# A graph-attention kernel: another order of the steps behind its last panel

### What does this kernel compute?

```python
# layer 0: attention of 4 heads, over the neighbours and the node itself
Wh = (x @ W0.T).reshape(n, 4, 32)
e = leaky_relu(score_l[:, :, None] + score_r.T[None], 0.2)   # score_l, score_r: Wh times a_l, a_r
alpha = softmax(where(A + eye > 0, e, -inf))
x = layernorm(x + elu(alpha @ Wh))
# layer 1: normalised aggregation
A2 = A + 2 * eye; dis = rsqrt(A2.sum(1))
x = layernorm(x + relu((A2 * dis[:, None] * dis[None, :]) @ x @ W1.T + b))
```

### What does the change do?

In turn 8 VectorE makes panel 7's remaining selects first; then panel 6's attend and norm run in turn beside panel 7's scores and weights, and judge (the flag's parts) comes last. ScalarE takes panel 6's root_var behind the exponential of panel 7's scores. TensorE runs 4 warming products instead of 14 ahead of turn_best, and the flag's sum moves behind the loop. In every panel's find, the reading of the firsts comes ahead of match_replace instead of behind it, with one more yield.

```diff
@@ -488,6 +488,7 @@
 
             def keep_warm(n):
 
+                pe.wait_ge(words_copied, 2 * PANELS)
                 for _ in range(n):
                     nc.tensor.matmul(ps_words[:, 0:2, :].rearrange("p j w -> p (j w)"), lhsT=ones_w[:],
                                      rhs=row_data[:].rearrange("p t s -> p (t s)")[:, 0:BANK], start=True,
@@ -536,11 +537,7 @@
                     turn_starts(q)
                     pack(q + 1, 4)
                 if q == PANELS:
-                    pe.wait_ge(bad_ready, 1)
-                    nc.tensor.matmul(ps_first[0:1, 0:1], lhsT=bad_row[:], rhs=cst[:, C_ROWS:C_ROWS + 1], start=True,
-                                     stop=True).then_inc(bad_summed, 1)
-                    pe.wait_ge(words_copied, 2 * PANELS)
-                    keep_warm(14)
+                    keep_warm(4)
                 if 1 <= q <= PANELS:
                     turn_best(q - 1)
                 if q < PANELS:
@@ -554,6 +551,9 @@
                     keep_warm(4)
                 if 1 <= q <= PANELS:
                     add_up(q - 1)
+            pe.wait_ge(bad_ready, 1)
+            nc.tensor.matmul(ps_first[0:1, 0:1], lhsT=bad_row[:], rhs=cst[:, C_ROWS:C_ROWS + 1], start=True,
+                             stop=True).then_inc(bad_summed, 1)
 
             def lin(q):
 
@@ -689,7 +689,8 @@
                     nc.scalar.activation(edge_data[:, q % 2, :, :], edge_out, ACT.Copy).then_inc(edges_saved, 1)
                 if q >= 2:
                     elu_exp(q - 2)
-                    root_var(q - 2)
+                    if q != PANELS:
+                        root_var(q - 2)
                 if q < PANELS:
 
                     act.wait_ge(starts_turned, q + 1)
@@ -700,6 +701,8 @@
                 if 1 <= q <= PANELS:
                     act.wait_ge(score_ready, q)
                     nc.scalar.activation(prob[:], score[:], ACT.Exp).then_inc(score_exp, 1)
+                if q == PANELS:
+                    root_var(q - 2)
                 if q + 1 < PANELS:
                     words(q + 1)
                 if q >= 2:
@@ -850,16 +853,17 @@
                 every = [all_keys[:, j, :, :].rearrange("p l s -> p (l s)") for j in range(TILES)]
                 mark(*(nc.vector.max(keys[:, j, 0:8], every[j]) for j in range(TILES)))
                 yield
-                settle()
-                gated()
-                mark(*(nc.vector.match_replace(rest_keys[:, j, :], keys[:, j, 0:8], every[j], 0.0)
-                       for j in range(TILES)))
                 dve.wait_ge(first_done, q + 1)
                 a = ps_first[:, 0:TILES]
                 nc.vector.scalar_tensor_tensor(out=off_middle[:], in0=a, scalar=-2.0, in1=degree[:, of(q)],
                                                op0=ALU.mult, op1=ALU.subtract).then_inc(middle_ready, 1)
                 mark(nc.vector.tensor_copy(row_data[:, of(q), FIRST], a),
                      nc.vector.tensor_copy(first[:, of(q)], a))
+                settle()
+                gated()
+                mark(*(nc.vector.match_replace(rest_keys[:, j, :], keys[:, j, 0:8], every[j], 0.0)
+                       for j in range(TILES)))
+                yield
                 settle()
                 gated()
                 mark(*(nc.vector.max(keys[:, j, 8:16], rest_keys[:, j, :]) for j in range(TILES)))
@@ -1078,11 +1082,12 @@
                     alternate(index(q))
                     chosen = selects(q)
                     alternate(normed, scored, later(5, some(chosen, 4)))
+                elif q == PANELS:
+                    alternate(chosen)
+                    alternate(in_turn(attend(q - 2), later(3, normed)), later(2, scored))
+                    judge()
                 else:
-                    alternate(attend(q - 2), chosen)
-                    if q == PANELS:
-                        judge()
-                    alternate(normed, scored)
+                    alternate(in_turn(attend(q - 2), normed))
             dve.wait_ge(bad_summed, 1)
             nc.vector.tensor_copy(flag[:], ps_first[0:1, 0:1]).then_inc(flag_set, 1)
 
```

### What did one profiled run look like?

The page is one execution under the profiler, slowest core; times in us unless marked ns, Lnnn a source line. Parts: engine busy times, 40 slices in busy tenths (PEclk is TensorE's granted clock), DMA queues, the critical chain, the costliest instruction groups (busy, mean ns, idle before and its releaser), DMA issues.

```text
span 368.1 us, 6452 instructions
## 1 busy us (share of the span) xinstructions
PE 213.1 (58%) x2248; PEld 174.0 (47%) x2248; DVE 217.9 (59%) x1094; ACT 121.8 (33%) x301; POOL 140.5 (38%) x148
## 2 busy tenths in 40 slices
PE   6681243357676667756677345733576959676530
PEld 2671141246575556746666244332255737445320
DVE  0220844759999999899999976557032664541230
ACT  3140231321273532634525360226023423332220
POOL 0000036073270633606235071003777777777400
PEclk9995555557556585575656756895697898999955
DMA  6999999999999999999993021000123232323201
GB/s 209 430 402 421 421 424 402 422 409 380 410 406 412 398 394 409 396 409 419 407 391 92 2 76 23 1 28 35 50 50 87 79 80 53 85 78 85 65 0 35
DMA packets 21768, 86.25 MB, mean 234 GB/s; under 512 B 4066, under 2 KB 8675, under 8 KB 13539
## 3 DMA queue, kind: packets, MB, share of 16 engines
q1 hardware_dynamic: 9938, 69.44, 46.2%
q0 software_dynamic: 4608, 9.74, 9.7%
q10 hardware_dynamic: 7186, 6.62, 5.2%
HBM read 79.36 MB, written 6.42 MB: 233 GB/s over the span
## 4 chain that ended last, share of the span: by engine, by line
DMA 41%; DVE 19%; POOL 19%; issue 8%; PE 6%; ACT 4%; SPq 1%; POOLq 0%; DVEq 0%; ACTq 0%
DMA s_ring<-adj_cols 39%; POOL s_ring L375 19%; PE s_ps_att L484 3%; DVE s_select L334 2%; PE s_ps_words L492 1%; DVE s_top L811 1%; DMA s_ring<-scaled_rows,s_all_idx 1%; ACT s_sign L632 1%; DVE s_att L1016 1%; DVE s_spread L888 1%; DVE s_gathered L984 1%; DVE s_att L1008 1%; DVE s_stats L1035 1%; DVE s_att L1013 1%; DVE s_att_exp L1026 1%
## 5 line engine op out<-in xcount | busy, mean ns | idle before, releaser
L364 POOL DMA_INDIRECT s_gathered<-table_rows,s_all_idx x72 | 69.8, 970 | 152.2 <-DVE s_all_idx L918 132.7
L375 POOL DMA_INDIRECT s_ring<-scaled_rows,s_all_idx x72 | 70.5, 979 | 53.0 <-DMA scaled_rows<-s_scaled 31.3
L484 PE MATMUL s_ps_att<-s_gathered,s_select 128*128 128x136 f32 x240 | 46.3, 377 | 6.4 <-DVE s_gathered L984 6.3
L401 PE MATMUL s_ps_words<-s_pack_w,s_ring 128*128 128x8 bf16 x1024 | 35.2, 168 | 23.5 <-DMA s_ring<-adj_cols 23.4
L484 PEld LDWEIGHTS s_ps_att<-s_gathered,s_select 128*128 128x128 f32 x240 | 44.9, 282 | 7.1 <-DVE s_select L334 5.5
L401 PEld LDWEIGHTS s_ps_words<-s_pack_w,s_ring 128*128 128x128 bf16 x1024 | 31.8, 103 | 30.1 <-DMA s_ring<-adj_cols 26.4
L584 PE MATMUL s_ps_att<-s_ring 128*128 128x256 f32 (+1 forms) x144 | 32.2, 374 | 23.4 <-DMA s_ring<-scaled_rows,s_all_idx 23.4
L1104 DVE SCALAR_TENSOR_TENSOR s_att<-s_ps_seg,s_dis,s_bias_sb 128x128 f32<-128x128 f32 x32 | 9.0, 343 | 57.3 <-PE s_ps_seg L563 57.3
L584 PEld LDWEIGHTS s_ps_att<-s_ring 128*128 128x128 f32 x144 | 25.6, 204 | 32.4 <-DMA s_ring<-scaled_rows,s_all_idx 29.6
L641 ACT ACTIVATE s_distance<-s_cst,s_off_middle 128x512 f16<-128x512 f32 (+1 forms) x32 | 19.6, 683 | 43.3 <-DVE s_off_middle L859 43.3
L429 PE MATMUL s_ps_edge<-s_row_data,s_spread 128*128 128x26 bf16 x120 | 10.6, 183 | 32.4 <-DVE s_spread L888 32.4
(11 more groups left out here) (168 smaller groups left out, 448.6 us busy)
## 6 DMA issues: line engine op xcount, KB each, us to landing
s_ring<-adj_cols SPq DMA_DIRECT2D x64, 1024.0 KB, 8.7
table_rows<-s_table ACTq DMA_DIRECT2D x4, 544.0 KB, 17.5
s_x_t<-x_cols SPq DMA_DIRECT2D x4, 512.0 KB, 8.2
scaled_rows<-s_scaled ACTq DMA_DIRECT2D x8, 256.0 KB, 5.3
out<-s_result ACTq DMA_DIRECT2D x8, 256.0 KB, 2.4
s_gathered<-table_rows,s_all_idx POOLq DMA_INDIRECT x72
s_ring<-scaled_rows,s_all_idx POOLq DMA_INDIRECT x72, 2.5
s_cst<-consts SPq DMA_DIRECT2D x1, 212.5 KB, 2.7
```

Source lines behind the costliest of these rows:

```text
L364: pool.indirect_dma_start(out=gathered[:, half, c, :], out_offset=None, in_=table_rows, in_offset=bass.IndirectOffsetOnAxis(ap=all_idx[:, ...
L375: pool.indirect_dma_start(out=rows2[:, q, c, :], out_offset=None, in_=scaled_rows, in_offset=bass.IndirectOffsetOnAxis(ap=all_idx[:, q, c: ...
L401: ins = nc.tensor.matmul(ps_words[:, j, w:w + BWORDS], lhsT=values[:, b, j * P:(j + 1) * P, 1], rhs=pack_w[:], start=False, stop=True, ski ...
L484: ins = nc.tensor.matmul(att_out[:, j // 2, j % 2, :], lhsT=select_cols(half, c, j), rhs=gathered[:, half, c, :], start=(c == WINDOW[j][0] ...
```

### How long did it take before?

| what | value |
|---|---|
| median of 3 runs | 367.19 us (365.66 to 367.28) |
| profiled execution | 370.15 us, span in its trace 368.1 us |
| busy share of the span | TensorE 58%, VectorE 59%, ScalarE 33%, GpSimd 38% |
| chain that ended last, by line | adjacency transfers 39%, second-stage gathers (L375) 19% |
| granted TensorE clock, 215 to 220 us | 0.50 |
| the same, 220 to 225, 225 to 230, 230 to 235 us | 0.68, 0.67, 0.65 |

### What was predicted before the run?

A chain of small dependent steps, no engine full, bounds the kernel; its end moves with panel 7's sum. That sum starts 6.1 us earlier, loses 2.6 us to the clock, ends 3.5 us sooner: 363.6 us, range 361.0 to 365.6.

### What happened to the run time?

Run time went down by 0.91%.

The kernel takes 363.83 us after the change (median of 6 runs, 362.56 to 364.12) against 367.24 us before (6 runs, 365.66 to 367.77): 3.4 us less, a ratio of 0.9909 with a 95% interval of 0.9886 to 0.9932. The span in the profiled execution went from 368.1 to 362.1 us; the profiled execution of before was one of 370.15 us, 3 us over its median, so the traces are compared stretch by stretch and not by their spans.

A forecast was written before the change was run, and what follows sets the result against it.

The forecast's parts named there:

- the score step: Panel 7's first score step on VectorE, behind three steps of attend, would come at about 226.1 us instead of 229.04.
- the clock: Panel 7's sum on TensorE, after four products and idle time, would begin at half clock: 2.6 us back.
- From the score step to the sum: Panel 7's distance to its weighted sum would be panel 6's 6.19 us instead of 9.39, without warming in the way.
- the small parts: Judge and the flag sum go into waits; firsts some 0.8 us earlier were to give nothing.
- the earlier firsts: Firsts come some 0.8 us earlier, but VectorE runs through that stretch without idling: nothing gained.
- The prediction's second reason: In earlier panels the adjacency transfers set the pace, so the firsts coming some 0.8 us earlier give nothing.
- The slower end: Panel 7's whole sum at half clock, 7.4 us, and its gathered rows 3 us late: about 368 us; chance slower 0.04.

### Why was the prediction right?

**The outcome and its cause.** The change made the kernel 3.4 us faster because panel 7's weighted sum on TensorE begins 6.2 us earlier, counted from the end of panel 6's, and loses 2.4 us of that to TensorE's lower clock. Turn 8, the stretch from panel 6's attend to panel 7's, took 17.93 us before and 14.13 us after. All behind it, 11.7 us to the first gather of the second stage and 91.2 us of gathers issued one by one by GpSimd, kept its length and moved with it. The prediction had these terms: 2.9 us at the score step, 3.2 us from there to the sum, 2.6 us back by the clock; they measured 3.1, 3.1 and 2.4. That its 363.6 us lie within 0.3 us of the measured 363.83 is luck in part: the interval of the ratio allows a gain of 2.5 to 4.2 us.

**The score step, 3.1 us.** The prediction put panel 7's score step, the first step of its scores on VectorE, 1.9 us behind panel 6's sum instead of 4.8, as VectorE works in its written order and the step no longer stands behind the last step of attend, judge (the parts of the flag) and a step of the moments. It came 1.73 us behind panel 6's first attend step, 4.79 us before. The prediction did not name panel 7's remaining selects, which stood between the steps of attend before, busy for 1.5 us, and now run during panel 6's sum. Neither of the two kernels that kept VectorE's old order, one with 4 products alone and one with the flag's sum alone moved, gained this part: both still had 4.79 us. The Trainium skill's page "TensorE: Matmul & The Clock Gate" (section "Architectural detail: the array is 16× 32×32, not 1× 128×128") says that VectorE's and ScalarE's queues are strictly first in, first out; the 4.79 us agree with it.

**From the score step to the sum, 3.1 us.** The prediction took the same distance of panel 6, 6.19 us, where nothing waited for a product, in place of 9.39 us. It was 6.27 us. The prediction named the 14 warming products (matmuls whose result nobody reads) as what stood in the way, and put the flag's sum among the small parts; the runs showed that this sum was the reason. The products stood there because the flag's sum ahead of them on TensorE waited for judge on VectorE until 228.58 us, and they then ran at half clock for the most part. With the flag's sum moved behind the loop alone, and all 14 products kept, the distance was 5.56 us; with 4 products alone, 5.79 us. Either cure takes the same wait away: alone they shorten the distance by 3.8 and 3.6 us, and the whole change, which has both beside the new order, by 3.1. In the new order the 14 products would still hold the sum back by 1.2 us: with all of the change but the fewer products the distance was 7.47 us, and turn 8 took 14.34 us. The 6.27 us are longer than the 5.56 in part because steps of panel 6's norm now stand between those of panel 7's weights: three of these, from the shift to the score, span 1.43 us from the first start to the last after the change, and 0.46 us with the flag's sum alone moved.

**The clock, 2.4 us back.** The prediction expected panel 7's sum to begin at half clock, behind four products and idle time, and to take the 6.34 us of panel 6's instead of 3.71. It took 6.09 us, with a granted clock of 0.50 from 230 to 235 us; the clock had fallen shortly before 230 us, in a pause of 2.8 us on TensorE. Twelve products instead of four in that pause, and nothing else, brought the sum to 3.64 us at a granted clock of 1.00, and the kernel to 360.37 us, 5.9 us under the kernel before beside it: this term is the clock's. The products did not hold the clock up: it fell while they ran, and was full again as the sum began. In the kernel before the clock had come back in the same way while the 14 products ran: 0.50 from 227 to 233 us, 1.00 from 233.5 us on, the sum at 238.43 us. The same page of the Trainium skill (section "HAM oscillation — how this bites in real kernels") says that waits between bursts of matmuls send the array back to half clock. The trace agrees in that the clock fell in a pause, but this pause, 2.8 us, is shorter than the waits of the page's example, and in the kernel with twelve products the clock fell with TensorE at work. The size of this term is less sure than the others: over the runs, sums that began in the lower clock took 4.64 to 6.27 us, by when the full clock came back, and panel 6's sum took 5.33 to 6.54 us in three kernels that are the same up to its end. That the term came within 0.3 us of its forecast is luck too.

**The small parts.** The prediction gave nothing for the earlier firsts (the places at which the neighbours of each row begin, from which VectorE makes the offsets for its spread), and that held as far as the runs can tell: put back to their old place they left the kernel 3.9 us under the kernel before beside it and turn 8 at 14.11 us. The offsets came 0.9 us later there, but the first spread came 10.07 us behind the words, 10.16 us with the firsts early, since VectorE has other work in between. The prediction's second reason, that in earlier panels the adjacency transfers set the pace, holds only in part: the chain of waits of the profiled execution before has 39% of its span in these transfers and runs through VectorE from about 150 us on, while the one after has 53%. That is not shown to be the firsts' doing: over the runs with the old place of the firsts the share is 21% to 53%. The slower end that the prediction priced, panel 7's gathered rows landing 3 us late, did not come: the score step follows a step of attend on VectorE without a gap. One part of the change the prediction did not name and no run tested alone: ScalarE's order. In the trace after, the exponential of panel 7's scores ran at 229.78 us, while root_var, which waits for panel 6's moments, ended at 231.62 us; in the old order the exponential would have stood behind it, some 1.8 us later by an estimate from these two times.

### What carries over to other kernels?

Where a program ends in a last, partly filled turn, read what each engine's order puts ahead of the step that the others wait for: here a check whose result is needed only at the end held a queue that fed the critical chain. Price two cures of one wait together and not one by one, as the second finds the wait gone. And before a wait is shortened, ask what it paid for: here the full clock had come back while the products in the way ran, and 2.4 of the 6.2 us went back without them until the new pause was filled.

### What did the runs show that was not expected?

The same sum of panel 7, the same matmuls on operands of the same shape, took 3.64 to 6.27 us over the seven kernels, by when TensorE's clock fell and came back. Fewer products could go with a shorter sum: with 4 products and the old order it took 4.64 us, with all 14 moved ahead 6.27 us. In the first the clock had fallen 4.9 us ahead of the sum and was full 2.1 us into it; in the second it fell 1.3 to 1.8 us ahead of the sum (0.70 from 230.5 to 231.0 us) and was full only from 238.0 us on, 5.7 us into it. In both, and in the kernel with twelve products in the pause ahead of the sum, it fell while TensorE was at work.

The same instructions also differ from one execution to the next. Panel 6's sum took 6.54, 5.75 and 5.33 us in three kernels that are the same up to its end, so one trace gives the length of a sum that begins at half clock only to about 1 us, while the steps ahead of panel 7's sum repeat closely (6.27 and 6.26 us from the score step to the sum in the two kernels that differ in the place of the firsts alone). What sets the moment at which the clock falls or comes back stays open.
